# Queries, keys and values of later batches multiplied ahead of the attention's turns, their split moved from VectorE to GpSimd

**Trace summary.** How to read it: one execution, slowest core, us unless ns; L and a number is a source line. 1 busy time by engine, 2 the same in 40 slices (tenths; PEclk the granted TensorE clock), 3 DMA queues, 4 the chain that set the end, 5 groups by cost and what they waited for, 6 DMA issues and landing times.

```text
span 260.3 us, 5285 instructions; the slowest of 8 cores (254.1 to 260.3 us)
## 1 busy us (share of the span) xinstructions
PE 230.8 (89%) x2092; PEld 175.1 (67%) x2092; DVE 182.9 (70%) x432; ACT 113.2 (43%) x235; POOL 19.3 (7%) x44
## 2 busy tenths in 40 slices
PE   5989999999999799988887957989799799889891
PEld 2464888999999699854444535557466598659670
DVE  6858449776988968948387862788759831567845
ACT  6392520734250450445633753757746356402300
POOL 5000000000000000000100000100100150016011
PEclk9999999999999999999999997999979899999997
DMA  6999998896799999940499991000000000000101
GB/s 137 302 328 329 330 341 289 263 284 238 217 314 351 265 152 223 174 143 0 81 155 346 104 115 35 4 0 3 3 3 0 3 3 0 0 3 1 35 0 38
DMA packets 18010, 36.52 MB, mean 140 GB/s; under 512 B 1937, under 2 KB 13698, under 8 KB 15554
## 3 DMA queue, kind: packets, MB, share of 16 engines
q1 hardware_dynamic: 17834, 36.06, 52.9%
q10 hardware_dynamic: 152, 0.13, 0.2%
HBM read 33.03 MB, written 2.77 MB: 138 GB/s over the span
## 4 chain that ended last, share of the span: by engine, by line
PE 27%; DVE 17%; issue 5%; POOL 1%; ACT 0%; POOLq 0%; DVEq 0%
DVE s_neg_max L1290 7%; PE banks L1597 5%; PE banks L1682 3%; PE banks L137 3%; PE banks L1581 3%; PE banks L1528 3%; PE banks L1552 2%; PE banks L1715 2%; DVE s_q_t L1297 1%; PE banks L1705 1%; PE banks L1622 1%; PE banks L170 1%; PE banks L1608 1%; POOL s_y_inv L1126 1%; DVE s_q_t L1302 1%
## 5 line engine op out<-in xcount | busy, mean ns | idle before, releaser
L879 PEld LDWEIGHTS banks<-s_gate_sel,s_tw 128*128 128x128 f32 x416 | 48.2, 192 | 1.4 <-issue 1.0
L879 PE MATMUL banks<-s_gate_sel,s_tw 128*128 128x64 f32 x416 | 48.2, 273 | 0.0
L1179 ACT ACTIVATE s_prob<-banks 128x448 f32<-128x448 f32 x64 | 33.7, 543 | 28.0 <-PE banks L1581 27.4
L1290 DVE TENSOR_REDUCE s_neg_max<-banks 112x3 bf16<-112x1464 f32 (+1 forms) x24 | 36.3, 1512 | 9.3 <-PE banks L1552 9.2
L137 PE MATMUL banks<-zeros 128*128 128x512 bf16 x140 | 40.5, 398 | 1.7 <-DVE zeros L375 1.2
L698 DVE SCALAR_TENSOR_TENSOR s_m_dve<-s_tw,s_gate,s_m_dve 128x256 f32<-128x256 f32 x84 | 35.2, 477 | 1.5 <-PE banks L922 1.1
L801 ACT ACTIVATE s_act_t<-banks,s_bias 128x112 f32<-128x112 f32 x32 | 8.7, 355 | 52.2 <-PE banks L910 40.6
L137 PEld LDWEIGHTS banks<-zeros 128*128 128x128 bf16 x140 | 13.6, 102 | 18.0 <-issue 7.7
L1581 PE MATMUL banks<-s_q_t,s_k_t 112*128 112x112 bf16 x256 | 23.1, 218 | 0.0
L1581 PEld LDWEIGHTS banks<-s_q_t,s_k_t 112*128 112x128 bf16 x256 | 17.7, 100 | 7.6 <-issue 3.7
L717 DVE TENSOR_TENSOR s_m<-banks,s_base 128x512 f32<-128x512 f32 x26 | 17.8, 684 | 0.7 <-PE banks L879 0.7
(11 more groups left out here) (242 smaller groups left out, 323.1 us busy)
## 6 DMA issues: line engine op xcount, KB each, us to landing
s_tw<-in_tw SPq DMA_DIRECT2D x16, 1024.0 KB, 10.7
k_parts<-s_k_split SPq DMA_DIRECT2D x4, 564.0 KB, 9.1
s_k_t<-k_parts SPq DMA_DIRECT2D x4, 564.0 KB, 16.6
s_base<-in_w_t SPq DMA_DIRECT2D x16, 128.0 KB, 11.5
s_v<-in_ctx_v SPq DMA_DIRECT2D x4, 408.0 KB, 14.9
s_k_raw<-in_ctx_k SPq DMA_DIRECT2D x4, 376.0 KB, 9.8
s_k_t<-k_parts SPq DMA_DIRECT2D x4, 376.0 KB, 16.6
s_weights<-in_weights SPq DMA_DIRECT2D x1, 1024.0 KB, 12.4
```

The costliest lines, as they stand in the source:

```text
L879: last = nc.tensor.matmul(w.bank(n % RING)[:, u * B * ER:(u + 1) * B * ER], tile(u), sel, start=True, stop=True)
L1179: nc.scalar.activation(prob[t % 2][:, c, :], w.bank(SCORE + n % SRING, P, TILE), ACT.Exp, scale=DH ** -0.5).then_inc(S["exp_done"], 1)
L1290: nc.vector.tensor_reduce(neg_max[half][:, ROWS + first:ROWS + end, 0], w.banks[0:T, MAX:MAX + end - first, 0:NKEY], AX.X, ALU.max, negate ...
```

**Timings so far.**

| what | us |
|---|---|
| time, median of 3 runs (lowest to highest) | 262.98 (261.98 to 263.68) |
| the profiled execution's own time | 262.44 |
| its span, slowest core (all cores 254.1 to 260.3) | 260.3 |
| TensorE matmul busy, whole span | 230.8 |
| VectorE busy, whole span | 182.9 |
| ScalarE busy, whole span | 113.2 |
| GpSimd busy, whole span | 19.3 |
| VectorE busy in 128 to 147 us / 147 to 170 us / 170 to 193 us | 14.58 / 14.25 / 16.98 |
| TensorE busy in the same stretches | 15.43 / 18.21 / 20.28 |

**Computes.**

```python
qkv = (x @ w_qkv.T).reshape(B, N, 3, H, D).transpose(2, 0, 3, 1, 4)
q, k, v = (qkv[0], qkv[1], qkv[2])
k = jnp.concatenate([extra_k, k], axis=2)      # 375 context keys, then 112 own keys
v = jnp.concatenate([extra_v, v], axis=2)
attn = jnp.einsum('bhnd,bhmd->bhnm', q * scale, k).astype(jnp.float32)
attn = jax.nn.softmax(attn, axis=-1).astype(dtype)
out = jnp.einsum('bhnm,bhmd->bhnd', attn, v)
out = out.transpose(0, 2, 1, 3).reshape(B, N, C)
return out @ w_proj.T + b_proj
```

**Patch.** The query, key and value products of batches 2 and 3, and the values of batch 1, are multiplied in the attention's opening, where the fillers between the first rough scores were. The float32 queries and keys of batches 1 to 3 are copied from PSUM into `raw`, which lies in a buffer that the last stage uses later; VectorE copies batch 1, ScalarE batches 2 and 3. `split_raw` does the split of batches 1 to 3 on GpSimd, all of it from SBUF. The lists of turns -2 to 0 are written out; in turn 0 the transposes of batch 1 stand in other places. GpSimd's other work stays, in a new order.

```diff
 def prep(b):
 
-    return OUT if b == 1 else PREP
+    return (PREP, OUT, PREP, SCORE)[b]
+
+
+def value_bank(b):
+
+    return SCORE + 1 if b == 2 else TAIL
 
...
-    pe.wait_ge(w.S3["v_done"], b)
+    pe.wait_ge(w.S3["v_done"], 2 if b == 3 else 0)
     for kk in range(KD):
-        last = w.nc.tensor.matmul(w.bank(TAIL, T, D), w.x_t3[:, b, kk, :], w.weights3[:, kk, 2 * D:3 * D],
+        last = w.nc.tensor.matmul(w.bank(value_bank(b), T, D), w.x_t3[:, b, kk, :], w.weights3[:, kk, 2 * D:3 * D],
                                   start=(kk == 0), stop=(kk == KD - 1))
     last.then_inc(w.S3["v_ps"], 1)
...
+def split_raw(w, eng, ops, b, raw):
+
+    S, qk, rest = w.S3, w.qk, w.rest
+    keys, queries = slice(H, 2 * H), slice(0, H)
+    if b == 1:
+        eng.wait_ge(S["raw_first"], 1)
+    else:
+        eng.wait_ge(S["raw_done"], b - 1)
+    eng.wait_ge(S["tr_ps"], 4 * b)
+    ops.tensor_copy(qk[:, :, 0, :], raw).then_inc(S["part1_done"], 1)
+    eng.wait_ge(S["part1_done"], b + 1)
+    ops.tensor_tensor(rest[:], raw, qk[:, :, 0, :], ALU.subtract).then_inc(S["rest_done"], 1)
+    eng.wait_ge(S["rest_done"], b + 1)
+    ops.tensor_copy(qk[:, :, 3, :], rest[:]).then_inc(S["part2_done"], 1)
+    eng.wait_ge(S["part2_done"], b)
+    ops.tensor_tensor(qk[:, keys, 4, :], rest[:, keys, :], qk[:, keys, 3, :], ALU.subtract)
+    ops.tensor_copy(qk[:, keys, 2:6:3, :], qk[:, keys, 0:1, :].broadcast_to([T, H, 2, DH]))
+    ops.tensor_copy(qk[:, keys, 1, :], qk[:, keys, 3, :]).then_inc(S["k_parts_done"], 1)
+    ops.tensor_tensor(qk[:, queries, 5, :], rest[:, queries, :], qk[:, queries, 3, :], ALU.subtract)
+    ops.tensor_copy(qk[:, queries, 1:5:3, :], qk[:, queries, 0:1, :].broadcast_to([T, H, 2, DH]))
+    ops.tensor_copy(qk[:, queries, 2, :], qk[:, queries, 3, :]).then_inc(S["q_parts_done"], 1)
...
 
+        def raw(b):
+
+            return weighted[:].rearrange("p j t -> p (j t)")[0:T, (b - 1) * 2 * D:b * 2 * D]\
+                .rearrange("t (g d) -> t g d", d=DH)
+
...
-        TURNS = range(-2, B - 1)
+        TURNS = range(1, B - 1)
...
+                parts_of(1)
+                pad(2)
+                pad(3)
+                add_bias(0)
+                add_bias(1)
+                add_bias(2)
+                add_bias(3)
+                parts_of(2)
+                parts_of(3)
+                exponents()
...
+                def keep_raw(b):
+                    act.wait_ge(S["qk_ps"], b + 1)
+                    nc.scalar.activation(raw(b), w.bank(prep(b), T).rearrange("t (g d) -> t g d", d=DH),
+                                         ACT.Copy).then_inc(S["raw_done"], 1)
+
+                def take_values(b):
+                    evacuate_values(w, act, b)
...
 
                 for half in range(2):
                     evacuate_keys(0, half)
-                    for place in (2, 1):
-                        later_queries(0, place, slice(half, half + 1), 1)
+                    early_queries(2, half)
+                    early_queries(1, half)
+                keep_raw(2)
+                take_values(1)
+                take_values(2)
+                keep_raw(3)
+                take_values(3)
+                evacuate_keys(1, 0)
+                exp(0, 0)
+                exp(0, 1)
+                evacuate_keys(1, 1)
+                for i in range(2, 8):
+                    exp(0, i)
+                later_queries(1, 2)
+                later_queries(1, 1)
+                for i in range(8, 12):
+                    exp(0, i)
+                evacuate_keys(2, 0)
+                exp(0, 12)
+
                 for b in TURNS:
-                    if b != -1:
...
+                def keep_first_raw():
+                    dve.wait_ge(S["qk_ps"], 2)
+                    nc.vector.tensor_copy(raw(1), w.bank(prep(1), T).rearrange("t (g d) -> t g d", d=DH)).then_inc(S["raw_first"], 1)
+
...
                 prepare()
+                evacuate_queries(0, 0)
+                evacuate_queries(0, 1)
+                keep_first_raw()
+                maximum(0, 0)
+                maximum(0, 1)
+                maximum(0, 2)
+                place_maxima(0, 0)
+                maximum(0, 3)
+                maximum(0, 4)
+                maximum(0, 5)
+                place_maxima(0, 1)
+                evacuate_queries(1, 0)
+                evacuate_queries(1, 1)
+                maximum(1, 0)
+                maximum(1, 1)
+                maximum(1, 2)
+
                 for b in TURNS:
-                    at(b, place_maxima, 0)
...
-                        split(w, dve, chain, 1)
-                    elif b > -1:
-                        at(b + 2, lambda n: split(w, dve, chain, n))
-                        at(b + 1, maximum, 0)
...
                 def query_key_half(b, kk):
-                    if kk == 0:
-                        pe.wait_ge(S["q_t_done"], 2 * b)
+                    if b == 2:
+                        pe.wait_ge(S["k_t_done"], 1)
+                    else:
+                        pe.wait_ge(S["q_t_done"], 2)
                     queries_keys(w, b, kk)
 
                 def tokens_values(b):
                     if b == 1:
                         pe.wait_ge(S["k_t_done"], 2)
-                    pe.wait_ge(S["added"], max(b - 3, 0))
+                    if b == 2:
+                        pe.wait_ge(S["q_t_done"], 1)
                     values(w, pe, b)
 
                 def turn_parts(b, n):
 
                     if n == 0:
                         pe.wait_ge(S["k_parts_done"], b + 1)
-                        pe.wait_ge(S["rest_done"], b + 1)
+                        if b == 0:
+                            pe.wait_ge(S["rest_done"], 1)
+                        if b == 1:
+                            pe.wait_ge(S["raw_done"], 2)
+                        if b > 1:
+                            pe.wait_ge(S["q_t_done"], 2 * b)
                     if n == 1 and b > 0:
                         pe.wait_ge(S["k_t_done"], 2 * b + 1)
                     if n == 2:
...
                         last = nc.tensor.matmul(w.bank(MAX + place, T, NKEY), q, k_t[k][at, h, FIRST:FIRST + NKEY],
...
-                    if b == 0 and unit < 3:
-                        w.keep_warm((4, 12, 6)[unit], SCORE + 1)
...
                 for n in (0, 2, 1, 3):
                     turn_parts(0, n)
-                w.keep_warm(2, MAX)
+                query_key_half(2, 0)
+                scores_by_query(0, 0)
+                query_key_half(2, 1)
+                tokens_values(1)
+                scores_by_query(0, 1)
+                tokens_values(2)
+                query_key_half(3, 0)
+                scores_by_query(0, 2)
+                query_key_half(3, 1)
+                turn_maxima(0, 0)
+                tokens_values(3)
+                scores_by_query(0, 3)
+                scores(0, 0)
+                scores(0, 1)
+                turn_parts(1, 0)
+                scores(0, 2)
+                scores_by_query(0, 4)
+                scores(0, 3)
+                turn_parts(1, 1)
+                scores(0, 4)
+                scores_by_query(0, 5)
+                turn_parts(1, 2)
+                scores(0, 5)
+                turn_maxima(0, 1)
+                outputs(0, 0)
+                scores(0, 6)
+                scores(0, 7)
+                turn_parts(1, 3)
+                scores(0, 8)
+                outputs(0, 1)
+                scores(0, 9)
+                scores_by_query(1, 0)
+                scores(0, 10)
+                scores_by_query(1, 1)
+                scores(0, 11)
+                turn_parts(2, 0)
+                scores_by_query(1, 2)
+
                 for b in TURNS:
-                    at(b - 1, scores, 12)
-                    if b != -1:
```

More of the change, by code:

```diff
@@ L44 @@
 SCORE, MAX, OUT, PREP, TAIL = 0, 2, 5, 6, 7
-NAMES3 = ("chain", "v_done", "v_ps", "qk_ps", "part1_done", "rest_done", "k_parts_done", "q_parts_done", "out_cleared",
+NAMES3 = ("chain", "part2_done", "raw_first", "raw_done", "v_done", "v_ps", "qk_ps", "part1_done", "rest_done", "k_parts_done", "q_parts_done", "out_cleared",
           "tr_ps", "k_t_done", "q_t_done", "max_ps", "max_done", "neg_ps", "neg_done", "s_ps", "exp_done", "o_ps",
@@ L1111, in _, with parts_of, pad, add_bias @@
             def _(pool):
-                pool.wait_ge(S["q_t_done"], 2)
-                for b in range(K_EARLY, B):
+                def parts_of(b):
+                    split_raw(w, pool, nc.gpsimd, b, raw(b))
+                def pad(b):
                     pad_keys(w, k_t[b]).then_inc(S["keys_padded"], 1)
-                pool.wait_ge(S["bias_ready"], 1)
-                for b in range(B):
-                    pool.wait_ge(S["q_t_done"], 2 * b + 2)
+                def add_bias(b):
+                    pool.wait_ge(S["bias_ready"], 1)
@@ L1118, in _, with exponents, power @@
                     nc.gpsimd.tensor_tensor(w.x_res[:, b, :], w.x_res[:, b, :], b_proj, ALU.add).then_inc(S["biased"], 1)
```

(172 more changed lines are left out.)

90 lines of the change are left out of this document (15 added, 75 removed).

**Forecast.** The second attention's alternation of TensorE scores and VectorE maxima was taken to set the pace. Gains of 0.4 and 3.4 us less 0.8 gave about 3 us, so 260.0 us was predicted, range 255.5 to 264.5.

**Outcome.** Run time went up by 1.1%.

The changed kernel takes 265.3 us (median of 4 runs, 265.14 to 265.63) against 262.48 us for the kernel before, measured beside it (261.04 to 263.68): a ratio of 1.0111, 95% interval 1.0056 to 1.0167. It is 2.8 us slower.

What follows compares the result with a forecast made beforehand.

Steps and rivals of the forecast that it cites:

- The sum, 0.4 + 3.4 - 0.8: Second attention: opening net of turn 0, plus turn 1's split and products, less the counter-term for GpSimd; about 3 us faster.
- products of 0.91 us per turn: Query and key products on the attention's chain of waits; moved to the opening's fillers' place, they should cost nothing there.
- The opening: Batch 1's split leaves VectorE and products replace TensorE's twelve fillers of 2.76 us; gain of 2 to 2.6 us.
- Turn 0: Gives the opening's gain back: late batch 1 transposes and copies put its first maximum near 149.4, against 149.75 before.
- Turn 1: Keeps its gain: about 2.5 us from the split moved off VectorE and 0.9 us from the products.
- GpSimd: Split on GpSimd: 5.5 us to the key parts, 7.5 in all; batch 2's keys stall up to 1 us.
- The way named to a slower kernel: GpSimd takes twice the estimate, TensorE waits some 5 us at batches 2 and 3's transposes: 266 us; slower overall 0.18.

**Why the prediction was wrong.**

The prediction was 260.0 us, 3 us faster, in a range of 255.5 to 264.5; the kernel took 265.3, 2.8 us slower than before.

**The main cause.** TensorE's granted clock fell to half in turns 0 and 1 of the attention, because products that had filled its waits were gone from the turns and the new order of turn 0 added waits. On core 3 TensorE was busy 1.63 us of 4 around the first fall and 2.36 around the fall in turn 1, where the kernel before had 2.63 and 2.99 and kept 1.00. With 30 products on zeros put into the waits and nothing else altered, the clock stayed at 1.00 there on every core, core 3 placed the last maxima 7.4 us sooner, and the kernel took 260.88 us instead of 265.3, a ratio to the kernel before of 0.9963 against 1.0111. With 8 of them, in turn 1 alone, no core had the fall of turn 1 any more, where seven had had it, and the time was 263.71. The Trainium skill, in "TensorE: Matmul & The Clock Gate", section "HAM oscillation — how this bites in real kernels", tells of a kernel whose TensorE waits 3 to 5 us for DMA between groups of matmuls, is throttled in each wait and starts each next group slow. This case's trace agrees on the slow start, with 1.70 us for 32 products at 0.50 and 0.96 at 1.00, but the waits around its first fall are shorter, two of 1.45 us, and are for ScalarE.

**The step that failed.** The sum, 0.4 + 3.4 - 0.8, took every duration at the full clock. Taking products of 0.91 us per turn off the chain was counted as gain; what they did for the clock was not a term. Counted from batch 0's first maximum, core 3 placed the last maxima 72.56 - 69.76 = 2.8 us sooner than in the kernel before when fillers held the clock, and 4.6 us later without them. That 2.8 is near the 3 us of the forecast partly by chance, as 1.5 us of it is clock that the kernel before lost in its opening on this core (4.75 - 3.2, below). In the kernel's time the fillers alone do not reach the forecast: a ratio of 0.9963 is 1 us, and with an interval up to 1.0012 even that is not clear of noise. The clock accounts for some 3.9 us of the 5.8 between forecast and result; the order of turn 0, below, is the second term that was mis-sized.

**The opening**, up to the fourth maximum of batch 0, was put at 2 to 2.6 us of gain. It gained 3.2 us against cores of the kernel before that ran it at full clock, and 4.75 on core 3, where the clock of the kernel before was 0.57 from 132 to 136 us, so that its twelve fillers took 4.29 us, against 2.76 on a core at full clock.

**Turn 0** was to give that gain back but for 0.4 us: right in direction, too small in size, and only half of the reason. Batch 1's first maximum was forecast hardly earlier than before; counted from the first maximum of batch 0 it came at 22.41 us on core 3 against 21.44. That the last transposes of batch 1 stand late in the new order was named. Not seen were ScalarE's two key copies of 0.92 us ahead of exponents that TensorE waits for, 1.45 us of standing each. Repairing either order alone brought that maximum to 18.1 us on every core: with the first exponents ahead of the key copies the kernel took 261.27 us (262.3 over all its runs), with the transposes early 262.6. The early transposes with 19 fillers besides took 259.07 us, 0.9871 of the kernel before, in the fastest 3 of 12 runs; over all of them it is 260.97 us, 0.9914.

**Turn 1** was to gain 2.5 us from the split that left VectorE and 0.9 from the products. On core 3, with the clock held by the fillers, the wait between the last placing of batch 1 and batch 2's first maximum shrank from 3.27 to 1.40 us, a gain of 1.9, and the stretch between the two placings of batch 1, which had held the products, only from 8.23 to 8.06, a gain of 0.2. The fillers stand in the products' place there, but on core 5, the fastest core of the changed kernel in this stretch, it took 7.94 without any: behind the products TensorE had waited for VectorE all the same.

**GpSimd** was estimated at 5.5 us to the keys of a batch and 7.5 for its whole split, with up to 1 us of stall. For batch 2 on core 3 it needed 4.2 and 5.7 us, and TensorE did not wait for it: batch 2's keys were ready at 155.01, their transposes were due at 155.84. So the 0.8 us that the sum took off for it was not there. The way named to a slower kernel, a GpSimd of twice the estimate, was therefore not the one. The Trainium skill, in "GPSIMD Engine Reference", section "3.1 Elementwise — side-by-side cycle accounting", gives about 2.6 cycles for each element of a two-input operation at 1.2 GHz, an estimate of 1.11 us for 512; the trace has 1.16; VectorE took 0.69 for the same subtraction, from PSUM.

**What to carry to other kernels.**

Work that fills the waits of TensorE may be worth more than its own time: before moving it, look at how long TensorE will stand in the stretch that it leaves, and put fillers there or close the waits. When a stretch shows TensorE fully busy at a clock of 0.50, look for the waits just ahead of it. And when lists are written in a fixed order, ask of each operation on an idle engine, such as ScalarE's copies here, whether a busier engine is waiting for the one behind it.

**What the runs showed of the hardware.**

The same instructions kept the clock on one core and lost it on another, in one execution: with the transposes of batch 1 put early and no fillers, cores 0 and 1 were both busy 2.93 us from 160 to 164 us at a granted clock of 1.00; from 164 to 168 us they were busy 2.96 and 2.95 us, at 1.00 and 0.69. The time is the slowest of eight cores, so a clock that falls on two of them can set the time: their spans were 257.8 and 259.2 us, those of the other six 251.4 to 255.5. Gaps of 2.5 to 3.1 us on TensorE that wait for nothing in the profile appear on some cores and not on others: 2.71 and 2.48 us on two cores of the kernel with early transposes and fillers, 3.10 us on one core of the kernel before, each in the midst of a group of eight transposes. What they are stays open here.
